# Small products of a four-layer graph network as tiles of the TensorE array, with another order of steps in phase three

### What does this kernel compute?

```python
h = _bn(_conv1d(relu(_bn(_conv1d(xc, conv1_w, 0))), conv2_w, 8))      # 17 taps along the nodes
x_conv = relu(h + xc)
s = x @ w_se.T + b_se                                                 # 3 codes for a node
sq = jnp.sum(s * s, axis=-1)
dist = sq[:, :, None] + sq[:, None, :] - 2.0 * jnp.einsum('bnd,bmd->bnm', s, s)
A = jnp.exp(-dist) * mask                                             # mask = adjacency
msg = jax.nn.relu(x @ w_msg.T + b_msg)
x_nmp = jnp.einsum('bnm,bmd->bnd', A, msg)
# GRU on x_conv, x_nmp and x; then layer three (three hops) and layer four (an MLP)
```

### What does the change do?

- The tap transforms go round the four row groups (`r`), one bank for each, instead of finishing one bank after the other; two sets of four banks alternate.
- The codes become fp32 matmuls from `x1c` with 32 weight columns, graph `g` writing partitions 32g to 32g+31, for a left and a right side. ScalarE makes a factor and VectorE the product for each side, so that nine rows per graph hold (-2s, s², 1) and (s, 1, s²).
- The distances of graph `g` contract nine rows in row group `g` and write bank `g`, columns 0 to 127; the exponential reads the four banks in one instruction.
- `pick` and `msg_bias` have 128 rows instead of 64.
- All engines run phase three in another order, with other banks; the last steps come one turn later.
- In phase one, the row sums and the loads for them come eight turns later; some SBUF tiles change places.

```diff
-            for b in range(TAP_BANKS):
-                outputs = tap_outputs(b)
...
-                psum = flat(bank[4 + b % 4])
-                for i, (r, j) in enumerate(outputs):
-                    last = pe.matmul(psum[:, i * HALVES:(i + 1) * HALVES], taps[32 * r:32 * r + TAPS, j, :],
-                                     tap_dft[32 * r:32 * r + TAPS, :], start=True, stop=True)
-                last.then_inc(set_pe, 1)
+            for q in range(TAP_ROUNDS):
...
+                count = len(tap_outputs(4 * q))
+                for i in range(count):
+                    for r in range(4):
+                        psum = flat(tap_bank(4 * q + r))
+                        last = pe.matmul(psum[:, i * HALVES:(i + 1) * HALVES],
+                                         taps[32 * r:32 * r + TAPS, 3 * q + i, :],
+                                         tap_dft[32 * r:32 * r + TAPS, :], start=True, stop=True)
+                        if i == count - 1:
+                            last.then_inc(set_pe, 1)
...
             def codes(k):
-                until(pe, "x1_hi", k)
-                until(pe, "x1_lo", k)
-                free(pe, ("msg", k))
-                split_product(pe, flat(bank[6]), *weight(SE), flat(x1_hi[k % 2]), flat(x1_lo[k % 2]), True, True
-                              ).then_inc(sem["pts_ps"], 1)
+                landed(pe, x1c_in, k)
+                free(pe, ("t2", k - 5), ("edge", k - 1), ("factor_r pts_r", k - 1))
+                for side in range(2):
+                    for g in range(G):
+                        last = pe.matmul(bank[1][ROWS * g:ROWS * (g + 1), side, :], code_w[:, side, :],
+                                         x1c[k % X1C_RING][:, g, :], start=True, stop=True)
+                last.then_inc(sem["pts_ps"], 1)
 
             def distances(k):
-                until(pe, "pts_l0", k)
-                until(pe, "pts", k)
-                free(pe, ("tr", k - 1), ("t2", k - 3), ("edge", k - 1))
-                by_graph(pe, bank[5], lambda g: pts_l[0:PTS_K, g, :], lambda g: pts_r[0:PTS_K, g, :]
-                         ).then_inc(sem["dist_ps"], 1)
+                until(pe, "pts_l", k)
+                until(pe, "pts_r", k)
+                free(pe, ("prop", k - 5), ("v", k - 2), ("edge", k - 1))
+                free(pe, ("factor_r pts_r", k), ("t2", k - 5), ("edge", k - 1))
+                free(pe, ("agg3_hi agg3_lo", k - 7), ("msg", k), ("z1", k - 8), ("edge", k - 1))
+                free(pe, ("xn_hi xn_lo", k - 1), ("z0", k - 8), ("edge", k - 1))
+                for g in range(G):
+                    own = slice(ROWS * g, ROWS * g + PTS_K)
+                    last = pe.matmul(bank[g][:, 0, :], points_lr[own, 0, :], points_lr[own, 1, :], start=True,
+                                     stop=True)
+                last.then_inc(sem["dist_ps"], 1)
...
-                nc.scalar.activation(edge[:], bank[5][:], ACT.Exp, scale=-1.0).then_inc(sem["edge"], 1)
+                nc.scalar.activation(edge[:], banks[:, 0:G, 0, :], ACT.Exp, scale=-1.0).then_inc(sem["edge"], 1)
...
-            def points(k, part):
...
+            def factors(k, side):
                 until(act, "pts_ps", k)
...
+                nc.scalar.activation(factor[:, side, :], bank[1][:, side, :], ACT.Identity,
+                                     bias=column("points", 3 * side + 2), scale=column("points", 3 * side + 1)
+                                     ).then_inc(sem[("factor_l", "factor_r")[side]], 1)
...
+                V.scalar_tensor_tensor(out=points_lr[:, side, :], in0=bank[1][:, side, :],
+                                       scalar=column("points", 3 * side), in1=factor[:, side, :], op0=ALU.add,
+                                       op1=ALU.mult).then_inc(sem[("pts_l", "pts_r")[side]], 1)
...
             for t in range(TURNS3):
-                stage(distances, t - 1)
-                stage(down3, t - 7, 1)
-                stage(hidden_n, t - 1)
-                stage(hop3, t - 4)
-                stage(inverse, t - 1)
-                stage(hidden3, t - 6, 0)
-                stage(hop1, t - 3)
-                stage(gather, t - 1)
-                stage(messages, t)
-                stage(hidden3, t - 6, 1)
-                stage(hop2, t - 3)
+                stage(codes, t)
+                stage(gather, t - 1)
+                stage(down3, t - 8, 0)
+                stage(messages, t)
+                stage(prop_in, t - 4)
+                stage(down3, t - 8, 1)
+                stage(hop3, t - 5)
+                stage(gather3, t - 7)
+                stage(hidden_n, t - 1)
                 stage(gate_x, t - 1, R_GATE)
-                stage(gather3, t - 5)
                 stage(gate_x, t - 1, Z_GATE)
-                stage(codes, t)
+                stage(gate_nmp, t - 1, R_GATE)
+                stage(distances, t)
+                stage(inverse, t)
+                stage(hop1, t - 4)
+                stage(gate_conv, t - 1, R_GATE)
+                stage(hidden3, t - 7, 0)
+                stage(hidden3, t - 7, 1)
                 stage(gate_nmp, t - 1, N_GATE)
-                stage(gate_nmp, t - 1, R_GATE)
                 stage(gate_nmp, t - 1, Z_GATE)
-                stage(y1_t, t - 2)
                 stage(gate_conv, t - 1, N_GATE)
-                stage(gate_conv, t - 1, R_GATE)
-                stage(prop_in, t - 2)
                 stage(gate_conv, t - 1, Z_GATE)
-                stage(down3, t - 6, 0)
+                stage(y1_t, t - 3)
+                stage(hop2, t - 4)
```

More of the change, by code:

```diff
@@ L21 @@
 CODES = 3
-CODE_ROWS = (0, 32, 64)
-PTS_K = CODE_ROWS[2] + CODES
+ROWS = 32
+PTS_K = 3 * CODES
 LN_EPS = 1e-5
@@ L68, in sem_of @@
             return ctx.enter_context(nc.semaphore(name))
-        bank = [ctx.enter_context(nc.psum_tensor(f"bank{i}", [P, G, P], F32)) for i in range(8)]
+        banks = ctx.enter_context(nc.psum_tensor("banks", [P, 8, G, P], F32))
+        bank = [banks[:, i] for i in range(8)]
         sem = {n: sem_of(n) for n in FIRST_STEPS + SECOND_STEPS + THIRD_STEPS}
@@ L188, in graph_layers @@
         rv = rows("rv")
-        hn = [rows(f"hn{c}") for c in range(H0)]
         x1_rows = rows("x1_rows")
@@ L192, in graph_layers @@
         hcp, hc = rows("hcp"), rows("hc")
-        y0 = rows("y0")
-        s = [rows(f"s{c}") for c in range(H0)]
+        last_s, last_hn = rows("last_s"), rows("last_hn")
         stage_tile = [rows(f"stage{i}") for i in range(3)]
@@ L197, in graph_layers @@
         wh = sb("wh", [P, HALVES, P])
+        y0 = rows("y0")
+        s = [rows(f"s{c}") for c in range(H0 - 1)] + [last_s]
+        hn = [rows(f"hn{c}") for c in range(H0 - 1)] + [last_hn]
         w1f = flat(stage_tile[0])
@@ L230, in graph_layers @@
         atc = [rows(f"atc{i}") for i in range(ATC_RING)]
-        pts_l, pts_r = rows("pts_l"), rows("pts_r")
+        factor, points_lr = sb("factor", [P, 2, P]), sb("points_lr", [P, 2, P])
         yh = [sb(f"yh{i}", [SLOTS, G, 2, P]) for i in range(YH_RING)]
@@ L335, in _ @@
                 stage(store_x1, t - 6)
-                stage(load_ad, t - 1)
+                stage(load_ad, t + 2 - 11)
             def load_x1(k):
@@ L397, in _ @@
                     stage(load_yh, t + 1)
-                stage(store, t - 8)
+                stage(store, t - 9)
             for i in range(OUT_RING):
@@ L408, in neighbours @@
                 landed(pe, x_in, k)
-                free(pe, ("agg agg_hi agg_lo", k - 1))
+                free(pe, ("agg_hi agg_lo", k - 1))
                 by_graph(pe, bank[6], lambda g: x_rows[k % X_RING][:, g, :],
@@ L415, in gram @@
                 until(pe, "agg_lo", k)
-                free(pe, ("hn1", k - 1))
+                free(pe, ("hn1", k - 1), ("prod", k - 1))
                 split_product(pe, flat(bank[0]), gram_hi[:], gram_lo[:], flat(agg_hi), flat(agg_lo),
@@ L421, in square_sums @@
                 until(pe, "prod", k)
-                free(pe, ("xh1", k - 9), ("hn2", k - 1))
+                free(pe, ("xh1", k - 9), ("hn2", k - 1), ("ms", k - 1))
                 for g in range(G):
@@ L434, in hidden @@
             def hidden(k, c):
+                until(pe, "agg_hi", k)
+                until(pe, "agg_lo", k)
                 if c == 0:
-                    until(pe, "agg_hi", k)
-                    until(pe, "agg_lo", k)
                     free(pe, ("hn0", k - 1))
                 if c == 1:
-                    free(pe, ("prod", k))
+                    free(pe, ("prod", k), ("hn1", k - 1))
                 if c == 2:
-                    free(pe, ("ms", k))
+                    free(pe, ("ms", k), ("xh1", k - 9), ("hn2", k - 1))
                 if c == 3:
@@ L478, in transform @@
                 else:
-                    free(pe, ("hn2", k + 8), ("xh1", k - 1))
+                    free(pe, ("hn2", k + 8), ("ms", k + 8), ("xh1", k - 1))
                 psum = flat(bank[(3, 1)[half]])
@@ L580, in messages @@
             def messages(k):
```

(168 more changed lines are left out.)

130 lines of the change are left out of this document (61 added, 69 removed).

### What does the profiler show before the change?

One profiled execution on the slowest core, in us unless ns is written; L12 is line 12 of the kernel. 1 busy time (PEld: TensorE's weight loads), 2 busy tenths in 40 slices (PEclk: granted clock), 3 DMA queues, 4 the chain that ended last, 5 costly groups with the idle time before them and its releaser, 6 DMA issues. The chain is left out here.

```text
span 1183.8 us, 24192 instructions
## 1 busy us (share of the span) xinstructions
PE 1129.8 (95%) x7851; PEld 1026.6 (87%) x7851; DVE 867.6 (73%) x2564; ACT 736.1 (62%) x1328; POOL 593.3 (50%) x528
## 2 busy tenths in 40 slices
PE   7899999999999879799999999999999999999984
PEld 7799999999999769678889899898989898989874
DVE  3378877777777713126878888888888888888984
ACT  3444455555555432156677778787878777787765
POOL 1044443434343226424565757575666666675754
PEclk9999999999999999979999999999999999999988
DMA  4123322232322134511011212121212121120001
GB/s 154 54 72 98 100 90 90 90 94 95 98 90 64 54 120 163 169 39 55 30 54 37 73 38 73 37 74 38 73 38 64 47 58 53 41 69 29 10 18 45
DMA packets 46962, 82.58 MB, mean 70 GB/s; under 512 B 5172, under 2 KB 15224, under 8 KB 46584
## 3 DMA queue, kind: packets, MB, share of 16 engines
q1 hardware_dynamic: 46840, 81.05, 21.7%
HBM read 55.34 MB, written 25.69 MB: 68 GB/s over the span
## 5 line engine op out<-in xcount | busy, mean ns | idle before, releaser
L162 POOL TENSOR_TENSOR rstd<-ve,minus_half 128x4 f32<-128x4 f32 x128 | 153.5, 1200 | 150.0 <-DVE ve L1012 144.3
L162 POOL TENSOR_TENSOR r_rms<-ms,minus_half 128x4 f32<-128x4 f32 x32 | 32.3, 1010 | 236.5 <-DVE ms L976 236.5
L454 PE MATMUL bank<-w,s 128*128 128x128 f32 x1024 | 135.1, 275 | 0.4 <-DVE y L990 0.4
L454 PEld LDWEIGHTS bank<-w,s 128*128 128x128 f32 x1024 | 126.9, 192 | 3.5 <-issue 0.5
L1322 POOL TENSOR_TENSOR edge_adj<-edge,atc 128x512 f32<-128x512 f32 x32 | 40.8, 1275 | 101.8 <-ACT edge L828 101.8
L755 ACT ACTIVATE s<-hn,cols 128x512 f32<-128x512 f32 x128 | 84.9, 712 | 10.9 <-DVE hn L983 10.3
L983 DVE SCALAR_TENSOR_TENSOR hn<-bank,cols,rv 128x512 f32<-128x512 f32 x128 | 86.8, 737 | 1.0 <-ACT rv L159 0.6
L149 PE MATMUL bank<-agg_hi,w_hi 128*128 128x512 f32 x192 | 86.9, 452 | 0.0
L1002 DVE BATCH_NORM_STATS2 stats<-y 128x6 f32<-128x128 f32 x384 | 82.7, 277 | 2.6 <-POOL y L1354 2.5
L155 PE MATMUL bank<-at,x_rows 128*128 128x128 f32 x512 | 71.3, 284 | 9.6 <-ACT x_rows L902 6.0
L155 PEld LDWEIGHTS bank<-at,x_rows 128*128 128x128 f32 x512 | 67.1, 199 | 14.1 <-ACT x_rows L902 7.3
(11 more groups left out here) (192 smaller groups left out, 3450.4 us busy)
## 6 DMA issues: line engine op xcount, KB each, us to landing
at<-in_at SPq DMA_DIRECT2D x32, 256.0 KB, 3.0
x_rows<-in_x SPq DMA_DIRECT2D x32, 256.0 KB, 2.9
ad<-in_ad SPq DMA_DIRECT2D x32, 256.0 KB, 2.7
x_scratch<-x SPq DMA_DIRECT2D x32, 256.0 KB, 3.2
x1c<-x_scratch SPq DMA_DIRECT2D x32, 256.0 KB, 2.6
atc<-in_at SPq DMA_DIRECT2D x32, 256.0 KB, 2.9
yh<-yh_scratch SPq DMA_DIRECT2D x32, 256.0 KB
out<-out_rows SPq DMA_DIRECT2D x32, 256.0 KB, 4.1
```

Of the source, the lines that this page charges most:

```text
L162: return nc.gpsimd.tensor_tensor(to[:], base[:], minus_half[:], ALU.pow)
L454: last = pe.matmul(bank[7][:, g, :], s[c][:, g, :], w2[:, c, :], start=(c == 0 and g == 0), stop=(c == H0 - 1), skip_group_check=True)
```

### How fast was the old version?

| what | us |
|---|---|
| median of 3 runs (lowest to highest) | 1186.98 (1185.79 to 1189.19) |
| the profiled execution, and its span | 1185.8, and 1183.8 |
| TensorE matmul busy | 1129.8 (95%) |
| VectorE busy | 867.6 (73%) |
| ScalarE busy | 736.1 (62%) |
| GpSimd busy | 593.3 (50%) |

### What was expected?

TensorE was taken to bound the kernel between 640 and 1130 us. 1187 - 42 (phase three) - 10 (tap stage) + 4 (drain) = 1139 us, 8 in 10 between 1120 and 1168.

### What happened to the run time?

Change in run time: -1.4%.

The changed kernel takes 1171.7 us (median of 4 runs, 1166.27 to 1174.37), the kernel before 1186.72 us in the same comparison: a ratio of 0.986, 95% interval [0.9837, 0.9883]. It is faster by 15 us where 48 us were forecast, and outside the stated range of 1120 to 1168 us.

A forecast was written before the change was run, and what follows sets the result against it.

The forecast's parts named there:

- the set-up: Tap stage before layer one: falls from 28 us to 13 us of VectorE copies plus filling, about 10 us saved.
- 42 us from phase three: Phase three: a turn of 18.3 us, 32 x 1.3 = 42 us saved.
- the price of TensorE's work: Phase three: TensorE needs about 18.1 us a turn after the change, against 19.6 us before.
- the wait for four free banks: Phase three: distances wanting four banks at once cause some waiting, giving 18.3 us a turn where TensorE needs 18.1 us.
- The price of what is removed: Phase three, per group: three code products of 1.25 us and eight serial distance instructions of 1.06 us go.
- The new steps: Phase three, per group: 16 code and 8 distance instructions, four at a time, take 0.53 + 0.26 us.
- The turn of before: Phase three before the change: x400 instructions at 16 a group are 25 groups, 19.6 us each.
- the way named as the strongest to a slower kernel: Phase three: column groups do not overlap and bank waits stall 1 us per turn; about 1215 us, slower 0.06.
- The drain: End of the kernel: with the pipeline one turn longer, it grows by about 4 us.
- That row groups overlap: Tap stage before the change: 136-column instructions averaging 109 ns hint that row groups overlap; column groups assumed alike.

### Why was the prediction wrong?

**The main cause of the 15 us** is the set-up. With the tap transforms alone put back in their old order the kernel took 1183.7 us instead of 1171.7 us: 12 of the 15 us. Single runs of the two with the same mean granted clock are 10 to 12 us apart (1166.27 and 1177.67 us at 0.992, 1169.8 and 1179.97 us at 0.989), so the clock does not make this difference. The stage of the tap transforms lasted 16.4 us instead of 28.0 us, and layer one, which waits for it, began 10.9 us earlier. The forecast had about 10 us for this, from the time that VectorE's copies need, and that term had the right size. Its reason holds in part only: VectorE waited 5.6 us for TensorE in the shorter stage too, so its copies alone did not set the pace.

**Why the other 33 us did not come.** The forecast wanted 42 us from phase three, a turn of 18.3 us instead of 19.6 us, 1.3 us less. Measured from one turn to the next the turn was 20.16 us before and 20.24 us after. Two terms failed: the price of TensorE's work (0.9 us a turn too good) and the wait for four free banks (0.45 us a turn too good).

- *The price of what is removed.* Code products were priced by the mean durations of their rows, 0.459 + 0.395 + 0.395 = 1.25 us, and distances at 132 ns for each of eight instructions, 1.06 us. Both count the overlap of neighbours in TensorE's pipeline: three fp32r products of 512 columns start 0.23 us apart, 0.70 us in all, and the distances pushed the next step back by 0.89 us. So 1.59 us were removed and not 2.31 us. Busy time over count, taken ahead of the forecast as what an instruction costs the engine, is no better here: 43.6/95 = 0.459 us, the same as the mean duration and twice the distance between starts. The new steps cost 0.57 us (codes) and 0.43 us (distances), against 0.53 and 0.26 us in the forecast. TensorE's own turn, free of waits, is 19.59 us, as a run showed in which only one VectorE step was moved; the true gain is 20.16 - 19.59 = 0.57 us a turn, where the forecast had 1.5 us. The steps give the same: 1.59 - 0.57 - 0.43 = 0.59 us. The turn of before was misread too: 490 us over 25 counted groups gave 19.6 us, while the starts of one instruction in successive turns are 20.16 us apart. The row with 400 instructions is that of 640 to 1140 us; from 640 to 1130 us the view of the kernel before counts 392, or 24.5 groups of 20.0 us:

```profile
L155 PE MATMUL bank<-t,atc 128*128 128x128 f32 x392 | 51.6, 274 | 0.0
```

- *The waiting.* The forecast allowed 0.2 us a turn for distances that want four banks free at once. The wait cost 0.65 us, more than the whole gain of 0.57 us. One of the four banks is read last by VectorE's `agg_lo` (the low half of what layer four gathers), which stood behind a four-element instruction that was itself held up to 1.20 us until a GpSimd instruction ended. With `agg_lo` moved ahead of that instruction, the turn fell from 20.24 to 19.59 us and the kernel from 1171.7 to 1157.9 us. So the mechanism was named and its size was wrong by a factor of more than three.

Asking for the banks later did not help. With TensorE's inverse transform put ahead of the distances the kernel took 1182.7 us: the next step then waited 0.81 us a turn for the exponential, which reads all four banks, and the turn was 20.44 us.

**What was right.** The change lets small products use separate parts of TensorE's array, groups of 32 rows or of 32 columns, at the same time. That these array tiles overlap, in row groups and in column groups alike, was an assumption for the latter: 16 code instructions in 0.57 us are 36 ns each, eight distance instructions in 0.43 us 54 ns each, where the distances of before, one after the other, cost 0.89/8 = 111 ns. So the way named as the strongest to a slower kernel, column groups that do not overlap, is refuted in that half; its other half, a stall of 1 us a turn for four banks, came at 0.65 us. The Trainium skill, page "TensorE: Matmul & The Clock Gate", section "Measured speedup vs the span model", states 3.07 times for four row tiles and 2.38 times for three column tiles, both of 512 columns. The trace agrees in kind, at 128 columns: 111/36 = 3.1 times for the column groups, and 111/54 = 2.1 times for the row groups. The drain grew by 6.0 us, where 4 us were forecast.

That row groups overlap was read from the tap stage of before, where a 136-column instruction takes 109 ns against 132 ns for 128 columns elsewhere. At the true 111 ns, 136 columns would take 118 ns one by one, and 109 ns would show next to nothing. The reading came out right for another reason: the stage probably ran at the lower clock. The windows view prints 1.00 there, but the trace's clock records begin at 50.1 us, and eight instructions of one line take nearly twice as long right behind the stage as at 54 us (TensorE's timeline, kernel before):

```profile
40.41 2.04 PE L155 MATMUL bank<-at,x_rows 128*128 128x128 f32 x8 [0.58 <-issue]
54.12 1.13 PE L155 MATMUL bank<-at,x_rows 128*128 128x128 f32 x8 [0.99 <-DVE agg_lo L964]
```

Their starts are 0.213 us apart at first, 0.112 us later. By the first figure an estimate for 136 columns one by one is 0.227 us; the 109 ns of before are then 2.1 times faster, and the 64 ns of after 3.5 times.

**What the forecast left out.** The eight turns in which the pipeline fills shrank by 13.2 us. Before, two waits stood at the start of phase three, for the low half of `x` and for the points. The waits view of TensorE, kernel before, 480 to 515 us (us in total, times, longest):

```profile
PE bank L149 <- POOL x_lo L1315: 4.7, 1, 4.7
PE bank L155 <- DVE pts_l L1127: 3.0, 1, 3.0
```

The windows view of the kernel before (busy us of TensorE, its weight load, VectorE, ScalarE and GpSimd, then the granted clock, the DMA share and GB/s) shows what followed:

```profile
496.00:500.00 4.00, 0.00 (x0) 0.00 (x0) 0.00 (x0) 1.11 (x2) 2.73 (x5) 0.65 0.56 154
500.00:504.00 4.00, 1.62 (x3) 0.84 (x3) 0.00 (x0) 1.65 (x3) 0.56 (x1) 0.50 0.80 249
...
512.00:516.00 4.00, 4.00 (x17) 3.34 (x16) 1.44 (x2) 0.60 (x1) 0.00 (x0) 0.50 0.25 70
```

TensorE did nothing from 496 to 500 us, and the granted clock was at 0.50, the lower of its two levels (1.2 of 2.4 GHz), until after 516 us. The kernel after starts with codes straight from `x1c`, with no split to wait for and no memsets ahead:

```profile
488.00:492.00 4.00, 1.79 (x14) 1.63 (x15) 0.54 (x2) 2.69 (x4) 1.03 (x1) 0.86 0.80 199
492.00:496.00 4.00, 4.00 (x31) 3.36 (x30) 0.75 (x1) 0.79 (x2) 1.46 (x2) 0.50 0.65 221
496.00:500.00 4.00, 4.00 (x23) 3.62 (x23) 1.30 (x3) 3.08 (x7) 1.27 (x1) 0.79 0.15 53
500.00:504.00 4.00, 4.00 (x32) 3.30 (x31) 0.02 (x1) 1.05 (x2) 1.30 (x2) 1.00 0.02 4
```

The idle stretch is shorter and the clock is back at 1.00 by 500 us. How much of the 13.2 us is the clock, and how much only work that the longer pipeline moves from the filling into the drain (+6.0 us), was not taken apart. With the taps put back the rest of the change was worth 3 us: the lead of 13.2 us was mostly spent again on longer turns (+5.6 us) and on the drain.

### What carries over to other kernels?

Price a matmul by the distance between starts in the timeline, not by its duration or by busy time over count: in a pipelined engine these hold the overlap with neighbours, here 0.39 us for 0.23 us. Row tiles are paid for in PSUM banks: a step that writes four banks at once inherits the latest reader of any of them in front and the reader of all of them behind, so list those readers on their own engines, and put work that touches none of the four banks after the step. When a wait shows up on the bound engine, move the releasing step in its own engine's order first: one moved line was worth 13.8 us here, almost as much as the whole change.

### What did the runs show of the hardware?

A VectorE instruction on four elements per row took 1.18 to 1.20 us in all 21 turns in which a GpSimd instruction on SBUF ran beside it, and 0.14 to 0.15 us when none did. With VectorE's order changed it started later beside the same GpSimd instruction and took 0.36 to 0.38 us, again ending 0.02 us after it. So small VectorE steps can carry a large GpSimd one into the critical order.

The granted clock fell in the middle of phase three of the kernel after, which did not happen in the kernel before. The windows view, kernel after, columns as above:

```profile
644.00:646.00 2.00, 1.27 (x13) 0.69 (x11) 1.97 (x10) 0.28 (x1) 0.90 (x1) 1.00 0.00 0
646.00:648.00 2.00, 2.00 (x21) 2.00 (x18) 0.78 (x2) 1.88 (x5) 0.00 (x0) 0.97 0.20 26
648.00:650.00 2.00, 2.00 (x10) 1.92 (x9) 0.93 (x2) 2.00 (x4) 1.52 (x2) 0.50 0.31 118
650.00:652.00 2.00, 2.00 (x8) 1.56 (x6) 2.00 (x8) 0.91 (x3) 2.00 (x3) 0.68 0.00 0
```

TensorE is idle for 0.73 of the 2 us from 644 us, then the clock falls to 0.50 for some 3 us, and the turn takes 21.98 instead of 20.24 us. It happened twice in the 23 full turns, and three times in the run with the tap transforms put back, which has the same phase three. The run with `agg_lo` moved ahead, which has no wait there, had the full clock from 600 to 1060 us. But the run whose wait stood behind the distances also kept the full clock, with waits of up to 0.8 us in every turn, so the wait alone does not explain the fall; this stays open.
